# Attention on graphs: scores of two rounds back to back on eight PSUM banks, row factors applied to the values

**Profiler page.** One profiled execution on the slowest core, in us unless ns is written; L12 is line 12 of the kernel. 1 busy time (PEld: TensorE's weight loads), 2 busy tenths in 40 slices (PEclk: granted clock), 3 DMA queues, 4 the chain that ended last, 5 costly groups with the idle time before them and its releaser, 6 DMA issues. The chain is left out here.

```text
span 1708.5 us, 45986 instructions
## 1 busy us (share of the span) xinstructions
PE 1697.7 (99%) x14385; PEld 1385.0 (81%) x14385; DVE 1632.1 (96%) x5814; ACT 1368.4 (80%) x5137; POOL 961.3 (56%) x1513
## 2 busy tenths in 40 slices
PE   9999999999999999999999999999999999999998
PEld 8888888888888888888888888888888888888876
DVE  8999999999999999999999999999999999999998
ACT  8878787788778877888788878887888788877876
POOL 3255556556565565555655655556556555565554
PEclk9999999999999999999999999999999999999999
DMA  7777777778777777778777777787777787777776
GB/s 243 205 214 213 231 236 223 227 217 236 222 220 229 232 218 224 226 214 242 216 228 225 227 230 219 217 240 224 228 219 230 223 230 225 231 219 228 216 219 191
DMA packets 275764, 382.61 MB, mean 224 GB/s; under 512 B 25152, under 2 KB 156480, under 8 KB 275392
## 3 DMA queue, kind: packets, MB, share of 16 engines
q1 hardware_dynamic: 275376, 379.42, 75.8%
q10 hardware_dynamic: 144, 0.26, 0.1%
HBM read 212.86 MB, written 166.72 MB: 222 GB/s over the span
## 5 line engine op out<-in xcount | busy, mean ns | idle before, releaser
L920 ACT ACTIVATE e_sb<-neg_a,neg_max 128x128 f32<-128x128 f32 x2048 | 793.1, 391 | 178.5 <-DVE neg_max L1110 178.5
L1110 DVE CUSTOM_DVE_ANT_0 neg_a<-ps_s,adj_sb 128x128 f32<-128x128 f32 x2048 | 440.7, 287 | 8.1 <-PE ps_s L713 6.3
L578 PE MATMUL ps_w<-xt_hi,w_lo 128*128 128x512 f32 x1012 | 409.3, 404 | 0.0
L579 PE MATMUL ps_w<-xt_lo,w_hi 128*128 128x512 f32 x1012 | 396.3, 392 | 0.0
L920 ACT ACTIVATION_READ_ACCUMULATOR e_sb<-neg_a,neg_max 128x1 f32 x2048 | 388.9, 190 | 0.0
L1166 DVE STREAM_TRANSPOSE e_b<-e_sb 128x1024 f32<-128x1024 f32 x254 | 316.3, 1245 | 27.3 <-DVE e_sb L1156 0.9
L1156 DVE SCALAR_TENSOR_TENSOR e_sb<-e_sb,r_inv 128x1024 f32<-128x1024 f32 x256 | 317.5, 1240 | 7.9 <-DVE r_inv L1150 0.2
L1118 DVE TENSOR_REDUCE neg_min<-neg_a 128x16 f32<-128x2048 f32 x128 | 292.6, 2286 | 4.4
L440 POOL TENSOR_TENSOR o_lo<-o_sb,o_hi 128x512 fp32r<-128x512 f32 x126 | 163.2, 1295 | 214.4 <-ACT o_sb L837 206.1
L581 PE MATMUL ps_w<-xt_hi,w_hi 128*128 128x512 f32 x1012 | 271.2, 390 | 0.0
L578 PEld LDWEIGHTS ps_w<-xt_hi,w_lo 128*128 128x128 f32 x1012 | 189.7, 187 | 57.2 <-issue 12.5
(11 more groups left out here) (137 smaller groups left out, 2779.6 us busy)
## 6 DMA issues: line engine op xcount, KB each, us to landing
blocks<-e_b SPq DMA_DIRECT2D x1016, 128.0 KB, 2.2
e_t<-blocks SPq DMA_DIRECT2D x126, 1024.0 KB, 7.3
x_sb<-x SPq DMA_DIRECT2D x121, 256.0 KB, 4.9
out<-x_sb SPq DMA_DIRECT2D x121, 256.0 KB, 3.4
xt_raw<-xt SPq DMA_DIRECT2D x120, 256.0 KB, 5.0
adj_sb<-adj SPq DMA_DIRECT2D x32, 256.0 KB, 5.2
neg_a<-xt SPq DMA_DIRECT2D x4, 256.0 KB, 4.9
v_sb<-wv SPq DMA_DIRECT2D x4, 256.0 KB, 6.8
```

The costliest lines, as they stand in the source:

```text
L578: pe.matmul(out, lhs_lo(c), rhs_hi(c), start=(c == 0), stop=False)
L579: pe.matmul(out, lhs_hi(c), rhs_lo(c), start=False, stop=False)
L920: last = act.activation(e_sb[:, i, h, :], neg_a[:, i, h, :], ACT.Exp, scale=-1.0, bias=neg_max[:, i, h:h + 1], accum_out=sums[:, i, h:h + 1])
L1110: last = dve.tensor_tensor_reduce(out=neg_a[:, i, h, :], in0=ps_s[h][:, i * NODES:(i + 1) * NODES], in1=adj_sb[:, g % PAIR, i, :], scale=- ...
```

**Starting point.**

| what | value |
|---|---|
| median of 3 runs | 1710.56 us (1709.97 to 1710.89) |
| span of the profiled execution | 1708.5 us |
| TensorE (PE) busy | 1697.7 us, 99% |
| VectorE (DVE) busy | 1632.1 us, 96% |
| ScalarE (ACT) busy | 1368.4 us, 80% |
| GpSimd (POOL) busy | 961.3 us, 56% |
| DMA, share of its 16 engines | 75.8% |
| granted TensorE clock, 900 to 1000 us | 1.00 |

**Task.**

```python
x = layernorm(x + gnn(x, adj, adj, Wq, Wk, Wv, Wo))      # x: 128 graphs x 128 nodes x 512, float32

def gnn(x, spatial_encoding, edge_encoding, Wq, Wk, Wv, Wo):
    q, k, v = split_heads(x @ Wq.T), split_heads(x @ Wk.T), split_heads(x @ Wv.T)   # 16 heads of 32
    bias = (spatial_encoding + edge_encoding)[:, None]
    a = einsum('bhnd,bhmd->bhnm', q, k) * scale + bias
    row_nonzero = any(a != 0, axis=-1, keepdims=True)
    a = where(row_nonzero, a, -inf)
    p = softmax(a, axis=-1)
    p = where(isnan(p), 0.0, p)
    o = einsum('bhnm,bhmd->bhnd', p, v)
    return merge_heads(o) @ Wo.T
```

**Patch.** Rounds are taken in pairs, "supers", 62 of them; the last four rounds run singly, in about the old way. All eight PSUM banks form two sets of four. In a super, TensorE makes the scores of round 2s into one set and of round 2s+1 into the other, then the values of rounds 2s-4 and 2s-3 and eight products, which go through the banks of the first set once the bias pass has emptied them one by one. The exponentials are written in place of the negated scores, in two buffers. They are transposed unscaled. The row factors are transposed apart, go through memory, are broadcast to the partitions of their heads, and VectorE applies them when it evicts the values.

```diff
+def products(s):
+    if s < 0:
+        return BEFORE
+    g = s // 2
+    if s == 0:
+        return [("k", 0, 2), ("q", 0, 2), ("k", 0, 3), ("q", 0, 3)] + [("v", 0, i) for i in range(GG)]
+    if s % 2:
+        a, b, to, of = 0, 1, g + 1, g - 1
     else:
-        plan = PLAN[t]
-    return [(kind, g + ahead, index) for kind, index, ahead in plan]
+        a, b, to, of = 2, 3, g, g - 2
+    todo = [("k", to, a), ("q", to, a), ("k", to, b), ("q", to, b), ("v", to, a), ("o", of, a), ("o", of, b), ("v", to, b)]
+    return [p for p in todo if p[1] >= 0]
...
+def bank_plan():
...
+        for n, use in enumerate(uses):
+            place[use] = (s % 2, n % BANKS)
+            before[use] = uses[n - BANKS] if n >= BANKS else ("scores", 2 * s, n)
+    return place, before
...
+def score_set(f):
+    return 0 if f >= SINGLE else (f // 2 + f) % 2
...
-        ps_w = [bank(f"ps_w{n}") for n in range(BANKS)]
-        ps_s = [bank(f"ps_s{h}") for h in range(TH)]
+        ps = [[bank(f"ps{n}_{b}") for b in range(BANKS)] for n in range(2)]
+        ps_s = ps[0]
...
+            def save_factors(f):
+                sp.wait_ge(factors_turned, f + 1)
+                if f > 1:
+                    sp.wait_ge(factors_moved[f % PAIR], 16 * TH * (f // PAIR))
+                to = factors_d[f % PAIR].rearrange("r (b j) -> r b j", b=BLOCKS)
+                for b in range(BLOCKS):
+                    sp.dma_start(to[:, b], r_t[BLOCK * b:BLOCK * b + GG * TH, f % PAIR, :]
+                                 ).then_inc(factors_saved[f % PAIR], 16)
+
+            def move_factors(f):
+                sp.wait_ge(factors_saved[f % PAIR], 16 * BLOCKS * (f // PAIR + 1))
+                if f > 1:
+                    sp.wait_ge(scaled, f - 1)
+                for h in range(TH):
+                    row = factors_d[f % PAIR, GG * h:GG * (h + 1)].rearrange("r n -> (r n)")
+                    sp.dma_start(r_sb[HD * h:HD * (h + 1), f % PAIR, :],
+                                 row.unsqueeze(0).to_broadcast([HD, GG * NODES])).then_inc(factors_moved[f % PAIR], 16)
...
+            def wait_emptied(use):
+                kind, g, index = use
+                if kind == "scores":
+                    pe.wait_ge(biased, GG * g + index + 1)
+                elif kind == "values" and g < SINGLE:
+                    pe.wait_ge(scaled, g + 1)
...
             def scores(f):
                 pe.wait_ge(k_copied, f + 1)
-                if f:
-                    pe.wait_ge(q_copied, f + 1)
+                pe.wait_ge(q_copied, f + 1)
+                if f % 2 and f < SINGLE:
+                    if f > 1:
+                        wait_emptied(products(f // 2 - 1)[-1])
+                elif f:
                     pe.wait_ge(biased, GG * f)
...
-            for f in range(LAST):
+            for s in range(SUPERS):
+                scores(2 * s)
+                scores(2 * s + 1)
+                for p in valued(s):
+                    values(p, range(GG), values_bank(p))
+                for kind, g, index in products(s):
+                    product(kind, g, index)
+            for f in range(SINGLE, LAST):
...
             def exps(f, i):
-                if f and i % 2 == 0:
-                    act.wait_ge(transposed, 2 * (f - 1) + i // 2 + 1)
-                act.wait_ge(biased, count("t", f, i))
+                act.wait_ge(min_done, 2 * f + i // 2 + 1)
+                e = e_sb[f % PAIR]
                 for h in range(TH):
-                    last = act.activation(e_sb[:, i, h, :], neg_a[:, i, h, :], ACT.Exp, scale=-1.0,
-                                          bias=neg_max[:, i, h:h + 1], accum_out=sums[:, i, h:h + 1])
+                    last = act.activation(e[:, i, h, :], e[:, i, h, :], ACT.Exp, scale=-1.0,
+                                          bias=neg_max[:, f % PAIR, i, h:h + 1], accum_out=sums[:, f % PAIR, i, h:h + 1])
                 last.then_inc(exp_done, 1)
...
+                if f < SINGLE:
+                    act.wait_ge(scaled, f + 1)
+                    copy(o_hi[:, slot, :], o_sb[:, f % PAIR, :]).then_inc(o_hi_done, 1)
+                    return
                 act.wait_ge(values_done, f + 1)
...
             def bias(f):
...
-                if f:
-                    dve.wait_ge(exp_done, GG * f)
-                    dve.wait_ge(abs_done, f)
+                if f > 1:
+                    dve.wait_ge(transposed, 2 * f - 2)
+                    dve.wait_ge(abs_done, f - 1)
+                for h in range(TH):
+                    for i in range(GG):
+                        last = bias_block(f, i, h, e_sb[f % PAIR])
+                    last.then_inc(biased, 1)
...
+            def scale_values(f):
+                if f > 1:
+                    dve.wait_ge(o_lo_done, f - 1)
+                dve.wait_ge(values_done, f + 1)
+                dve.wait_ge(factors_moved[f % PAIR], 16 * TH * (f // PAIR + 1))
+                dve.scalar_tensor_tensor(out=o_sb[:, f % PAIR, :], in0=values_bank(f)[:, :], scalar=BIG,
+                                         in1=r_sb[:, f % PAIR, :], op0=ALU.min, op1=ALU.mult).then_inc(scaled, 1)
...
+            for s in range(SUPERS):
+                b, a, former = 2 * s, 2 * s + 1, 2 * s - 1
+                bias(b)
+                smallest(b, 0)
+                smallest(b, 1)
...
+                if s > 1:
+                    scale_values(b - 4)
+                largest(b)
+                if s > 1:
+                    scale_values(a - 4)
+                any_nonzero(b)
+                if s:
+                    reciprocals(former)
+                    turn_blocks(former, 0)
+                    row_factors(former)
+                    turn_blocks(former, 1)
+                    turn_factors(former)
...
+                bias(a)
+                smallest(a, 0)
+                smallest(a, 1)
+                reciprocals(b)
+                largest(a)
+                turn_blocks(b, 0)
+                row_factors(b)
+                any_nonzero(a)
+                turn_blocks(b, 1)
+                turn_factors(b)
```

More of the change, by code:

```diff
@@ L83, in count, with late_products, outputs @@
+def late_products(f):
+    g = GROUPS - 1
+    return {SINGLE: [("k", g, 2), ("q", g, 2), ("v", g, 2), ("o", g - 2, 2)],
+            SINGLE + 1: [("k", g, 3), ("q", g, 3), ("v", g, 3), ("o", g - 2, 3)],
+            SINGLE + 2: [("o", g - 1, i) for i in range(GG)],
+            LAST: []}[f]
+def outputs(s):
+    return [GG * g + index for kind, g, index in products(s) if kind == "o"] if s >= 0 else []
 def count(kind, g, index):
     return GG * g + index + 1
[L87 to L91, removed]
@@ L94, in bank_uses, with valued, late_valued @@
[L94 to L102, removed]
+def valued(s):
+    return [2 * s - 4, 2 * s - 3] if s > 1 else []
+def late_valued(f):
+    return {SINGLE: [SINGLE - 4, SINGLE - 3], SINGLE + 1: [SINGLE - 2, SINGLE - 1],
+            SINGLE + 2: [SINGLE], LAST: [LAST - 2]}[f]
@@ new lines, in bank_plan @@
+def bank_plan():
+    place, before = {}, {}
+    for n, use in enumerate(BEFORE):
+        place[use], before[use] = (1, n), None
+    for s in range(SUPERS):
+        uses = [("values", p, 0) for p in valued(s)] + products(s)
+        if s == SUPERS - 1:
+            for f in range(SINGLE, PHASES):
+                uses += [("values", p, 0) for p in late_valued(f)] + late_products(f)
+            uses += [("o", GROUPS - 1, i) for i in (0, 2, 3)] + [("values", LAST - 1, 0)]
+        for n, use in enumerate(uses):
+            place[use] = (s % 2, n % BANKS)
+            before[use] = uses[n - BANKS] if n >= BANKS else ("scores", 2 * s, n)
+    return place, before
@@ L105, in o_slot @@
+PLACE, FORMER = bank_plan()
+def score_set(f):
+    return 0 if f >= SINGLE else (f // 2 + f) % 2
 def o_slot(g, tile):
     return tile + 2 * (g % PAIR) if tile < 2 else tile + 2
[L109 to L126, removed]
@@ L129, in build, with chunk @@
-def build(nc, xt_d, x_d, adj_d, wq_d, wk_d, wv_d, wo_d, out_d, blocks_d):
+def chunk(s, second):
+    g = (s + 3) // 2 if s % 2 else (s + 2) // 2
+    return (g, (0 if s % 2 else 2) + second) if s > 0 and g < GROUPS else None
+def build(nc, xt_d, x_d, adj_d, wq_d, wk_d, wv_d, wo_d, out_d, blocks_d, factors_d):
     ctx = ExitStack()
@@ L229, in build @@
         moved = [sem(f"moved{n}") for n in range(PAIR)]
+        factors_turned = sem("factors_turned")
+        factors_saved = [sem(f"factors_saved{n}") for n in range(PAIR)]
+        factors_moved = [sem(f"factors_moved{n}") for n in range(PAIR)]
+        scaled = sem("scaled")
         turned = sem("turned")
@@ L268, in build @@
         w_stage = {"v": v_sb[:, 0], "o": x_sb[:, :, :]}
-        xt_stage = {(0, c): neg_a[:, c].rearrange("p a b -> p (a b)") for c in range(CH)}
+        xt_stage = {(0, c): e_sb[0][:, c].rearrange("p a b -> p (a b)") for c in range(CH)}
         xt_stage |= {(1, c): e_t[:, 1, 512 * c:512 * (c + 1)] for c in range(CH)}
@@ L280, in x_row, with place @@
```

(347 more changed lines are left out.)

360 lines of the change are left out of this document (128 added, 232 removed), and 7 rows, old and new, of tables (FIRST_PLAN, PLAN).

**Outcome.** New time over old: 1.0137, so slower.

The changed kernel takes 1733.98 us (median of 4 runs, 1732.87 to 1734.49) against 1710.4 us of the kernel before: ratio 1.0137, 95% interval 1.0122 to 1.0151. It is 23.6 us slower. The span of its profiled execution is 1731.1 us (before: 1708.5 us).

A forecast was written before the change was run, and what follows sets the result against it. TensorE was taken to set the pace. From a 1708.5 us span, 16 to 23 us were gained over 62 pairs, less 6 us for switch waits and 3 us for the start: 1698 us predicted, range 1684 to 1715 us.

The forecast's parts named there:

- Leaving the wide products for the scores costs about 0.27 us: On TensorE, leaving products for scores and returning costs 0.16 + 0.11 = 0.27 us; one such excursion falls away per pair.
- Two score batches in a row share 0.1 us: On TensorE, two score batches in a row should share another 0.1 us of filling and draining.
- a new wait at the switch takes 0.1 us: Values wait for a bank emptied by the bias pass, second scores for the last product's eviction: 0.1 us a pair, 6 us.
- VectorE does not become the limit: VectorE, 1632 us busy before, is freed of some 1.5 us a round, so it does not become the limit.
- The factor traffic is off the path: The extra transfers of row factors cost no time, since values now run two pairs late.
- The first pairs cost 3 us more: At the start, first pairs run without values and fewer outputs, with VectorE the slower there: 3 us more.
- The strongest way to a slower kernel: Both switch waits end late every time, 0.5 us a pair: 31 us against 20 us gained, 1722 us; slower overall had 0.22.
- The net gain that the prediction saw in the middle: Over 62 pairs, 0.25 to 0.37 us each, 16 to 23 us, with 6 us taken off for waits at the switch.

**Why the prediction was wrong.**

The main cause of the measured 23.6 us: the change makes the steady part 0.2 us a pair faster, some 12 us in all, and loses some 35 us in filling and draining its deeper pipeline. That is shown by length: with half the graphs the changed kernel was 29.7 us slower than the old one at half the graphs, not half of 23.6 us. Taking off 64 steps leaves 25 us for the ends of the old kernel and 61 us for those of the new one. About half of this loss is shown to come from the order of tasks in the queues: with that order mended at both ends the changed kernel took 1717.1 us. What makes the other half, nearly all of it in the drain, stays open.

Point by point:

- *Leaving the wide products for the scores costs about 0.27 us, and once in two rounds it falls away.* Right. The eight products of a pair take 22.02 us, where twice four took 11.11 and 11.15 us: 0.24 us a pair. The Trainium skill ("TensorEngine Tiling (Array Packing)", Key Properties) says that a change of tiling mode drains TensorE. The trace agrees as far as it shows it: the scores are 32-row matmuls, the products use all 128 rows, and the time came back where one such excursion went.
- *Two score batches in a row share 0.1 us, and a new wait at the switch takes 0.1 us.* Right in kind, a little off in size: without the gap the two batches take 2.07 us for 2.20 us, and the gap behind them is 0.16 to 0.21 us. A wait between the two batches, for the last product to be evicted, does not show.
- *VectorE does not become the limit.* Right: 1632 us busy became 1322 us, 2.4 us a round and not 1.5 us as forecast, and its bias pass waits 351 us for scores.
- *The factor traffic is off the path, since values run two pairs late.* Right in the middle, wrong at the end: there the values come to follow two rounds behind, and a broadcast of factors that waited 4.0 us for VectorE kept the blocks of round 123 from being issued.
- *The first pairs cost 3 us more, for VectorE is the slower there.* This step failed, in size and in reason. The fill lost 9.9 us, and VectorE had no part in the largest piece, a 7.03 us wait for blocks whose transfer stood behind a load, behind GpSimd, behind ScalarE's rounding of the output weight. With GpSimd's two tasks in the other order and nothing else, the kernel took 1724.65 us, 9.3 us less.
- *The sum was made of pairs and a start; the end had no term.* This is the larger error. From the scores of round 124 on, the old kernel needs 66.4 us and the new one 96.0 us. Only 4.6 us of these 29.6 us are work put off; 25 us are lost, 19.3 us of them in waits of over 1 us, of which the old kernel has none there. The lag that hides the transfers in the middle is run down there, in four single rounds whose last values come two rounds behind and not two pairs. Issuing the blocks ahead of the factors, and normalising two rows, storing them and loading the next a round sooner, brought the kernel to 1726.55 us, 7.4 us less; with the order of the start mended too, it took 1717.1 us.
- *The strongest way to a slower kernel, half a microsecond lost at every switch, 1722 us.* Wrong place. The kernel did become slower, but not by this: the step of a pair shows no such loss, and at half the length the difference grew.

The net gain that the prediction saw in the middle was 10 to 17 us, and some 12 us came. Its terms add up to about 1700 us, not 1698 us, which changes little beside the 36 us lost at the ends, for which it had 3 us. It forecast a faster kernel because it read one stretch at 900 us for the whole run.

**What to carry to other kernels.**

A deeper software pipeline can cost more at its two ends than its steady step gives back, as 36 us against 0.2 us a pair here. Write down a term for the fill and one for the drain, with the work put off and the waits that appear when the lag is run down, before multiplying the gain by the number of steps. Two lengths of the same kernel split a difference into a part by step and a part paid once, where the steps in between are alike. At the ends look at the order in each in-order queue: a task that is early enough in the middle can hold back the one that TensorE needs next.

**What the runs showed of the hardware.**

A wait of some microseconds cost more than itself. Stretches near the start of the changed kernel (us, then busy us with counts of PE, PEld, DVE, ACT and POOL, then the granted TensorE clock, DMA share, GB/s):

```profile
61.00:67.00 6.00, 3.69 (x98) 2.81 (x96) 5.87 (x34) 5.89 (x27) 6.00 (x6) 1.00 0.00 1
67.00:73.00 6.00, 0.00 (x0) 0.00 (x0) 4.04 (x10) 2.17 (x9) 1.77 (x2) 0.76 0.91 305
73.00:76.00 3.00, 2.82 (x34) 2.35 (x35) 0.83 (x3) 0.00 (x0) 0.00 (x0) 0.50 0.82 273
```

TensorE was idle from 66 to 73 us, and the granted clock went from 1.00 to 0.50, the lower of its two levels, 1.2 GHz. The values of one round took 1.86 us (73.18 to 75.04 us) where two rounds take 1.88 us at full clock, and the first matmuls of the next product started 0.43 us apart in place of 0.23 us. The same happened at the end: after 7.11 and 1.92 us of waiting the granted clock from 1691 to 1702 us was 0.67, and the scores that start at 1701.82 us took 2.02 us, not 1.10 us. The Trainium skill ("TensorE: Matmul & The Clock Gate", What's actually happening) says that a gate passes half the pulses while TensorE is idle and that activity releases it; the trace agrees. So letting GpSimd make the low part of x ahead of that of the output weight gave back 9.3 us, where the wait itself was 7.03 us.
